# Far loop of a graph-network kernel: augmented matmuls over 65 rows, 62 of them zeros, in place of 3

**Profile.** One profiled execution on the slowest core, in us unless ns is written; L12 is line 12 of the kernel. 1 busy time (PEld: TensorE's weight loads), 2 busy tenths in 40 slices (PEclk: granted clock), 3 DMA queues, 4 the chain that ended last, 5 costly groups with the idle time before them and its releaser, 6 DMA issues.

```text
span 841.5 us, 10422 instructions
## 1 busy us (share of the span) xinstructions
PE 699.9 (83%) x3673; PEld 360.2 (43%) x3725; DVE 577.8 (69%) x980; ACT 406.1 (48%) x665; POOL 211.0 (25%) x203
## 2 busy tenths in 40 slices
PE   4677989994995599999995573894999999899895
PEld 3554444442453433333334462441444444344463
DVE  3665049999498778868887778896788788801314
ACT  3877030001214477667663585646676676502314
POOL 4754006777000000000002014573144323200000
PEclk9989999997998589999998565896999999999999
DMA  8771971111000000000000105960000000595001
GB/s 308 292 259 73 421 317 43 52 54 51 2 1 2 9 1 1 0 1 0 1 1 1 50 2 213 423 259 5 1 1 1 0 1 1 206 424 220 1 1 50
DMA packets 20693, 78.88 MB, mean 94 GB/s; under 512 B 2976, under 2 KB 10144, under 8 KB 12448
## 3 DMA queue, kind: packets, MB, share of 16 engines
q1 hardware_dynamic: 15776, 56.17, 17.4%
q0 software_dynamic: 4864, 22.03, 7.0%
HBM read 58.26 MB, written 19.92 MB: 93 GB/s over the span
## 4 chain that ended last, share of the span: by engine, by line
PE 45%; DVE 23%; issue 17%; ACT 6%; POOL 6%; DMA 1%; POOLq 0%; SPq 0%; DVEq 0%; ACTq 0%
PE PS L538 12%; PE PS L846 7%; DVE arena L1426 7%; POOL arena L530 6%; PE PS L820 5%; PE PS L600 4%; ACT arena L1079 4%; PE PS L661 4%; PE PS L835 3%; DVE arena L1496 3%; DVE arena L1495 2%; PE PS L621 2%; PE PS L824 2%; DVE arena L1441 2%; DVE AT L1426 1%
## 5 line engine op out<-in xcount | busy, mean ns | idle before, releaser
L1079 ACT ACTIVATE arena<-PS 128x1024 f32<-128x1024 f32 (+8 forms) x89 | 78.2, 883 | 187.5 <-PE PS L538 52.4
L1079 ACT ACTIVATE arena<-arena 128x1024 f32<-128x1024 f32 (+16 forms) x128 | 106.8, 835 | 98.3 <-DVE arena L1429 85.5
L538 PE MATMUL PS<-AT,arena 128*128 128x512 bf16 x559 | 127.7, 382 | 13.2 <-DVE arena L1426 12.3
L1079 ACT ACTIVATE arena<-arena,S 128x128 f32<-128x128 f32 (+1 forms) x116 | 84.2, 726 | 28.3 <-DVE S L1429 21.8
L1020 PE MATMUL PS<-AT,arena 128*128 x366 | 88.7, 391 | 0.5 <-issue 0.2
L538 PEld LDWEIGHTS PS<-AT,arena 128*128 128x128 bf16 x576 | 55.7, 98 | 76.6 <-issue 13.3
L458 POOL DMA_INDIRECT arena<-in_x_dram,arena x64 | 61.3, 958 | 63.7 <-DVE arena L1496 44.5
L1432 DVE SCALAR_TENSOR_TENSOR arena<-arena 128x1024 f32<-128x1024 f32 (+3 forms) x51 | 61.0, 1197 | 23.1 <-ACT arena L1079 22.6
L1426 DVE TENSOR_TENSOR arena<-PS,arena 128x1024 f32<-128x1024 f32 (+6 forms) x54 | 57.9, 1081 | 13.1 <-PE PS L835 12.4
L1426 DVE TENSOR_TENSOR AT<-PS,AT 128x512 bf16<-128x512 f32 x64 | 40.4, 685 | 34.2 <-ACT AT L1079 34.2
L846 PE MATMUL PS<-arena 128*128 128x512 f32 x128 | 63.3, 617 | 0.0
(11 more groups left out here) (241 smaller groups left out, 1088.5 us busy)
## 6 DMA issues: line engine op xcount, KB each, us to landing
arena<-in_adj_dram SPq DMA_DIRECT2D x16, 1024.0 KB, 7.5
adjacency_transposed<-AT SPq DMA_DIRECT2D x16, 1024.0 KB, 15.9
AT<-adjacency_transposed SPq DMA_DIRECT2D x16, 1024.0 KB, 20.9
arena<-in_x_dram,arena POOLq DMA_INDIRECT x64, 2.5
features<-XC SPq DMA_DIRECT2D x1, 1024.0 KB, 5.1
weighted_features<-arena SPq DMA_DIRECT2D x1, 1024.0 KB, 5.2
out_dram<-XC SPq DMA_DIRECT2D x4, 256.0 KB, 2.3
AT<-adjacency_transposed,arena POOLq DMA_INDIRECT x16, 13.3
```

The costliest lines, as they stand in the source:

```text
L538: return nc.tensor.matmul(ACC[:, bank(n)], lhs[:, k, :], src[:, k, bank(n)], start=first, stop=k == T - 1 and lhs is XSl and not closing, ...
L1079: return nc.scalar.activation(out_, in_, func, **kw)
```

**Starting point.**

- time, median of 3 runs: 851.32 us (850.86 to 852.62)
- the profiled execution's own time: 843.26 us
- its span, first to last instruction: 841.5 us
- TensorE (PE) matmuls busy: 699.9 us, 83%
- TensorE weight loads (PEld) busy: 360.2 us, 43%
- VectorE (DVE) busy: 577.8 us, 69%
- ScalarE (ACT) busy: 406.1 us, 48%
- GpSimd (POOL) busy: 211.0 us, 25%
- mean granted TensorE clock: 0.910 of full speed
- the augmented matmuls: 64, first at 296.4 us, last at 439.0 us

**Reference program.**

```python
def _L1_gnn_ref(x, adj, att_w, att_b):
    x_tan = _logmap0(x, c)
    x_loc = _logmap(x[:, None, :], x[None, :, :], c)
    left = x_tan @ att_w[:d]
    right = x_tan @ att_w[d:]
    att = jax.nn.sigmoid(left[:, None] + right[None, :] + att_b) * adj
    support_t = jnp.einsum('ij,ijd->id', att, x_loc)
    return _proj(_expmap(x, support_t, c), c)

x = _layernorm(x + _L0_gnn_ref(...), axis=-1)
x = _layernorm(x + _L1_gnn_ref(x, adj, L1_gnn_att_w, L1_gnn_att_b), axis=-1)
x = _layernorm(x + _L2_gnn_ref(...), axis=-1)
x = _layernorm(x + _L3_gnn_ref(...), axis=-1)
```

**Modification.** The two augmented matmuls of each unit contract over rows 0 to 64 of `CA` and `XA` instead of rows 0 to 2. GpSimd clears these 65 rows of both (one memset over the 8 KiB that the two tiles share, seen as f32) once TensorE has finished the first layer's sums, the last readers of what lay there before. ScalarE waits for that before it writes rows 0 to 2 of `XA`, and later of `CA`.

```diff
 STEPS = {
-    "gpsimd": ["zeros", "selector", "constants", "lookup_constants", "sort_constants", "column_logit_parts", "row_logit_parts",
+    "gpsimd": ["zeros", "selector", "constants", "lookup_constants", "far_rows_cleared", "sort_constants", "column_logit_parts", "row_logit_parts",
         "sorted_features_split"],
...
         XA, CA = at(24, N, BF16), at(28, N, BF16)
+        FAR_ROWS, XAC = 65, at(24, N)
...
+            pool.wait_ge(s_sb, NB)
+            nc.gpsimd.memset(XAC[0:FAR_ROWS, :], 0.0).then_inc(raises("far_rows_cleared"), 1)
+
             general = general_path(pool)
...
-                        ins = nc.tensor.matmul(dst[:, n * BANK:(n + 1) * BANK], CA[0:3, jj], XA[0:3, g],
+                        ins = nc.tensor.matmul(dst[:, n * BANK:(n + 1) * BANK], CA[0:FAR_ROWS, jj], XA[0:FAR_ROWS, g],
                                                start=False, stop=True)
...
             act.wait_ge(*reached("alpha_rows"))
+            act.wait_ge(*reached("far_rows_cleared"))
             copy(XA[0:3, :], WRK[0:3, :]).then_inc(raises("alpha_rows_copied"), 1)
```

**Forecast.** TensorE was taken to bound the kernel where the change acts. From 851.3 us, less 9.2 for the loop's units, plus 0.5 where the halves meet and 0.2 for the zeros, it predicted 842.8 us, 80% range 840.8 to 847.5.

**After the run.** Change in run time: -1.2%.

| | before | after |
|---|---|---|
| time, median (range) | 851.97 us (850.86 to 853.28, 4 runs) | 841.55 us (839.90 to 842.84, 4 runs) |
| ratio, 95% interval | | 0.9876 (0.9852 to 0.9900) |
| profiled execution | 843.26 us | 842.84 us |
| its span, granted clock | 841.5 us, 0.910 | 841.1 us, 0.903 |

The change made the kernel 10.4 us faster. The two profiled executions, though, are equally long: the timed runs of the kernel before fall into two groups, 843 to 846 and 850 to 854 us (20 and 28 of 48 later runs; the four in the table are all of the upper one), and the profile shown ahead was taken in the lower one; the experiments bring a profile of the upper.

What follows compares the result with a forecast made beforehand.

Steps and rivals of the forecast that it cites:

- TensorE bounds the loop, and about 0.30 us a unit is weight loading that shows where the array goes from 128 rows to 3 and back: Far loop: TensorE busy 45.84 of 46.00 us; 65 rows hide the loads, a unit taking 4.30 us instead of 4.61.
- 30 or 31 units give 9.2 us: Far loop: the saving of about 0.30 us a unit is all on the path, about 9.2 us.
- 0.5 us is lost where the halves meet: Where the loop's halves meet: TensorE already waits 0.28 us for VectorE, whose chain doesn't shorten; 0.5 us given back.
- The zeros cost at most a few tenths, since ScalarE needs them late: Near 262 us: a memset of about 1.8 us, needed at 280 us; 0.2 in the sum, through VectorE.
- case for the other side: 65 rows keep the exposed loads, the memset slows VectorE before the loop by 1.8 us: 853 us; chance of slower 0.04.
- No other stretch has a term in the sum: Whole kernel: the sum holds only the loop's 9.2 us, 0.5 where halves meet and 0.2 for the zeros.
- one forecast: Theory of the 64-row run: loads stay hidden only above half the array, so 4.61 us a unit, 852 us.

Runs made afterwards that it cites:

- the second profile of before: The kernel before, unchanged, profiled once more: 852.74 us, in the upper group, with a span of 851.0 us.

**Why the prediction was right, and where two of its steps were not.**

The main cause of the 10.4 us is the far loop's unit: 4.31 us in place of 4.61, because the weight loads around the two augmented matmuls are hidden once these contract over 65 rows. In the steady loop that is 8.4 us (138.6 to 130.2), and with the loop's entry 8.7 us against a kernel that clears the same rows but contracts over 64 of them (149.35 to 140.68).

What is left of the 10.4 us no run ties to the 65 rows, and the total is a less sure measure of the change than the loop is. The four timed runs of the kernel before (850.86 to 853.28 us) all fell into the upper of its two groups of times; the change stands some 10 us below that group and only about 3 below the lower one, into which 20 of 48 later runs fell.

- *TensorE bounds the loop, and about 0.30 us a unit is weight loading that shows where the array goes from 128 rows to 3 and back.* Right, and shown three ways. The loads that began with their own matmuls before now begin 0.21 us ahead of them. With 64 rows in place of 65 the unit was 4.61 us again and the loads showed again. With the 3-row matmuls put between the others, so that the height changes four times a unit and not twice, the unit grew to 4.81 us; the same order with 65 rows took 4.31 us. The Trainium skill, page "TensorEngine Tiling (Array Packing)", section "Tiling Modes", lists tiles of 32 and 64 rows beside the whole 128: by it 64 rows still fit a tile of half the array and 65 do not. The trace agrees: 4.61 us with 64 rows, 4.31 with 65.
- *30 or 31 units give 9.2 us.* Right: the loop and its entry gained the 8.7 us above after 0.3 had been lost where the halves meet (next point), which makes 9.0.
- *0.5 us is lost where the halves meet.* The mechanism was right, the size smaller. Before, TensorE's message and adjacency matmuls there took 3.34 us by start times where their like take 2.69, so 0.65 were lost; after, 3.53 against 2.58, so 0.95. The change gave back 0.3 us.
- *The zeros cost at most a few tenths, since ScalarE needs them late.* Wrong: they cost 1.4 us. Nobody waits for the zeros themselves. But the memset runs in the serial stretch in which VectorE normalises the first layer, and VectorE was held up until it ended: a 128x4 TENSOR_SCALAR took 1.60 us in place of 0.17, ending at 266.81 us where the memset ends at 266.78. ScalarE waited for that result, and the stretch grew by 1.4 us, from 15.9 to 17.4 rounded, in each of the five profiles with the clearing. The prediction had named this blocking, at 1.8 us, but only in its case for the other side. The Trainium skill, page "SBUF — State Buffer", section "Who interferes with whom", says that GpSimd and a VectorE tensor_scalar in a two-port mode share ports that whoever comes first holds for its whole instruction. The trace agrees: the wait lasted until the memset's end, and the VectorE instruction just before, which reads PSUM, kept its 0.34 us; which mode the held-up instruction ran in, no row shows.
- *No other stretch has a term in the sum.* Wrong by about 2.9 us, and it hid the error above. At the loop's entry TensorE is still at the lower of its two clocks, 1.2 GHz, after a serial stretch in which it had stood idle for 10 us at once and then worked in short bursts. From the first distance matmul to the first message matmul took 13.56 us in a profile of before at 851.0 us of span, 10.93 in one at 841.5, 11.12 with the clearing and 3 rows, 10.69 with the clearing and 64 rows, and 10.43 after the change. Of the 3.13 us between the first and the last of these, 0.26 lie between 64 rows and 65, at nearly the same clock (mean 0.84 and 0.80); the other 2.87 go with an earlier rise of the clock (mean 0.53 over the 13.56 us).

So against the profile of before that matches its timed runs, the sum is, in spans: 8.4 from the steady loop, 3.1 at its entry and 0.2 behind the ranking of the third layer, less 1.4 for the clearing, 0.2 on the way from there to the loop, 0.1 ahead of the clearing and 0.1 between the loop and the ranking; that is the 9.9 us between 851.0 and 841.1. The forecast of 842.8 us came out 1.25 us from the measured 841.55, but its total is better than its parts, and that is luck: 1.2 us of cost and 2.9 of gain had been left out. The sum started from 851.3 us, a time of the upper group; from the 844 us or so of the lower group, to which its own profile belongs, it would have given about 835.5 us, and no run of the changed kernel came below 839.78.

The profile of before on which it rested was of the lower group, 841.5 us of span. Against that one the gain of 8.9 us in the loop and its entry is given back almost whole: 1.4 us for the clearing, 3.8 behind the loop, where that one execution was granted more clock (49.7 us after the change at a mean of 0.62, 45.9 there at 0.70), 2.5 in how early each reached the loop, the clearing aside, and 0.7 behind the ranking of the third layer. Two traces compared by their spans alone would have shown no effect at all.

What stays open is how the total goes with the loop. With the same clearing and 64 rows the kernel took 844.97 us, only 3.4 us more than the change, although its loop and entry are 8.7 us longer. Between the profiles of the two (844.7 and 841.1 us of span) the change loses 3.3 us ahead of the clearing, where it has not yet acted and where two profiles of the changed kernel differ by 1.9 us themselves, and 1.7 us behind the ranking of the third layer. Whether such losses come with the shifted times or are chance is not shown.

Open, too, is whether the clearing itself moves the rise of the clock. With the clearing and 3 rows the kernel took 846.55 us (845.31 to 849.20 in 10 runs); its ratio, 0.9986 (0.9950 to 1.0021), does not tell it from before. With the clearing and 64 rows it does, barely: 0.9957 (0.9922 to 0.9993). None of these 20 runs was above 849.2 us, while 28 of 48 runs of the kernel before were at 850 or more, so a part of the distance to the upper group may come with the clearing and not with the 65 rows.

**What to carry to other kernels.**

Where TensorE is full and short-row matmuls stand among full-height ones, look at the weight loads ahead of and behind them: here a load that started with its matmul rather than in front of it cost its whole time, at both changes of height, and padding the contraction with zeros to 65 rows removed both (a unit of 4.61 us became 4.31) for nothing in streaming time. Write the zeros where VectorE is not on the path: here GpSimd's memset of 1.80 us held up VectorE until it ended, and the serial work by 1.4 us. And before two traces are compared stretch by stretch, see that each belongs to the time it is to explain.

**What the runs showed of the hardware that was not expected.**

- The boundary is sharp, as one forecast had it: 64 rows cost 4.61 us a unit, exactly as 3 rows do, and 65 rows 4.31. A pair of changes of height costs about 0.20 us around bf16 loads, and 0.30 where the load behind it is f32 (0.19 us long by itself, against 0.10).
- A GpSimd memset of 65 partitions held up a VectorE instruction of 4 elements a partition for 1.4 us (1.60 in place of 0.17).
- In a serial stretch the granted clock differs from one execution to the next. Ahead of the loop, after the change and in the second profile of before (clock is the third number from the end):

```profile
288.00:292.00 4.00, 1.88 (x21) 1.26 (x19) 3.55 (x18) 2.26 (x3) 0.10 (x1) 0.93 0.00 0
```

```profile
288.00:292.00 4.00, 2.81 (x21) 2.28 (x22) 3.73 (x12) 1.66 (x3) 0.10 (x1) 0.50 0.00 0
```

All five profiles with the clearing show such a rise ahead of the loop, and none of the three without it; TensorE's instructions in that stretch are the same. What sets it was not isolated.
